# Attention in one batch element per core: the p times v visits and the transposition of the partial sums move by one step

## The edit

The visit of four key tiles is made at steps 0 and 4 of a head in place of steps 1 and 5, on the same tiles. The ring of exp tiles has five slots in place of six. TensorE's transposition of the partial sums, and VectorE's reduction and reciprocal behind it, move from step 1 to step 0; on TensorE the transposition stands behind the visit and the chain items, in the last step too, where it stood ahead of the visit. All loops end one step sooner, and the remaining output items of the last step go ahead of its visit.

```diff
-    LAG = 2
-    PF = 6
+    PF = 5
@@ scalar, vector
-            for s in range(TILES + 2):
+            for s in range(TILES + 1):
@@ vector
-                if t == 1 and 1 <= hd < HEADS - 1:
-                    read_k(("qk", hd + 1, 1))
-                    read_q(("qk", hd + 1, 1))
-                if hd and t == 1:
+                if hd and t == 0:
                     dve.wait_ge(part_turned, hd)
                     nc.vector.tensor_reduce(den[:], ps_m[0:BLOCKS, 0:P].rearrange("c (b k) -> c k b", k=BLOCK), AX_X,
                                             ALU.add).then_inc(den_done, 1)
...
                     nc.vector.reciprocal(inv_row[:], den[:]).then_inc(inv_copied, 1)
+                if t == 1 and 1 <= hd < HEADS - 1:
+                    read_k(("qk", hd + 1, 1))
+                    read_q(("qk", hd + 1, 1))
@@ tensor: next_max
-                    wait(pe, den_done, hd - 1)
+                    wait(pe, inv_copied, hd - 1)
@@ tensor: steps
-            for s in range(TILES + LAG):
+            for s in range(TILES + 1):
...
-                if hd == HEADS and t == 1:
-                    turn_part(hd)
-                if s > LAG + 1 and s % VISIT == 1:
-                    for u in range(s - LAG - VISIT + 1, s - LAG + 1):
+                if s == TILES:
+                    for c, k in out_items:
+                        out_item(c, k)
+                    out_items = []
+                if s and s % VISIT == 0:
+                    for u in range(s - VISIT, s):
                         values(u)
...
-                if 0 < hd < HEADS and t == 1:
-                    turn_part(hd)
+                if hd and t == 0:
+                    pe.wait_ge(part_done, hd)
+                    nc.tensor.transpose(ps_m[0:BLOCKS, 0:P], part[:], ident[:]).then_inc(part_turned, 1)
```

More of the change, by code:

```diff
@@ L755, in turn_max @@
                 nc.tensor.transpose(ps_m[0:KT, 0:P], nmx[:], ident[:]).then_inc(max_turned, 1)
-            def turn_part(hd):
-                pe.wait_ge(part_done, hd)
-                nc.tensor.transpose(ps_m[0:BLOCKS, 0:P], part[:], ident[:]).then_inc(part_turned, 1)
             def turn_v(c):
```

## The program it belongs to

```python
def reference(x, in_proj_w, in_proj_b, out_proj_w, out_proj_b):   # x: (8, 768, 32, 32) float32
    y = group_norm(x, G=32, eps=1e-5)                              # no affine part
    xs = y.reshape(b, c, s).transpose(0, 2, 1)                     # s = 1024, c = 768
    q, k, v = split(xs @ in_proj_w.T + in_proj_b, 3)               # 12 heads of 64
    scores = einsum('bhqd,bhkd->bhqk', q, k) / sqrt(64)
    attn = softmax(scores, axis=-1)
    o = einsum('bhqk,bhkd->bhqd', attn, v)
    o = o.transpose(0, 2, 1, 3).reshape(b, s, c) @ out_proj_w.T + out_proj_b
    return x + o.transpose(0, 2, 1).reshape(b, c, h, w)
```

## The kernel as it stood

| | before |
|---|---|
| median of 2 runs | 472.23 us (471.59 to 472.87) |
| the profiled execution's own time | 471.46 us |
| its span on the slowest core | 469.0 us (cores: 467.0 to 469.0) |
| granted TensorE clock, mean of a core | 0.989 to 0.993 |
| TensorE matmuls busy | 454.2 us, 97% |
| TensorE weight loads busy (overlapping the matmuls) | 307.9 us, 66% |
| VectorE busy | 259.6 us, 55% |
| ScalarE busy | 209.8 us, 45% |
| GpSimd busy | 268.6 us, 57% |
| DMA, mean over the span | 41 GB/s |
| share of TensorE in the chain that ended last | 89% |

### Profiler output for the unedited kernel

The page is one execution under the profiler, slowest core; times in us unless marked ns, Lnnn a source line. Parts: engine busy times, 40 slices in busy tenths (PEclk is TensorE's granted clock), DMA queues, the critical chain, the costliest instruction groups (busy, mean ns, idle before and its releaser), DMA issues.

```text
span 469.0 us, 5195 instructions; the slowest of 8 cores (467.0 to 469.0 us)
## 1 busy us (share of the span) xinstructions
PE 454.2 (97%) x1960; PEld 307.9 (66%) x1960; DVE 259.6 (55%) x392; ACT 209.8 (45%) x254; POOL 268.6 (57%) x125
## 2 busy tenths in 40 slices
PE   5789999999999999999999999999999999999897
PEld 5667767657666666766675676667666665766575
DVE  3877553565565564645645655655556378431336
ACT  1426563555527436435544364374265464333110
POOL 2861187474655666645765647566456779559400
PEclk9889999999999999999999999999999999999999
DMA  7601101101100110201111001102001100011017
GB/s 214 195 1 34 35 0 34 36 22 35 57 0 2 56 35 0 58 0 28 30 34 34 24 0 58 34 0 58 0 4 55 35 10 20 28 34 58 0 22 268
DMA packets 9336, 19.38 MB, mean 41 GB/s; under 512 B 2048, under 2 KB 2272, under 8 KB 9312
## 3 DMA queue, kind: packets, MB, share of 16 engines
q1 hardware_dynamic: 9312, 19.06, 13.3%
HBM read 15.81 MB, written 3.19 MB: 41 GB/s over the span
## 4 chain that ended last, share of the span: by engine, by line
PE 89%; DVE 5%; DMA 2%; ACT 1%; POOL 1%; POOLq 1%; issue 1%; SPq 0%
PE ps_c L717 19%; PE ps_o L777 18%; PE ps_m L744 11%; PE ps_s L886 10%; PE ps_c L721 10%; PE ps_s L888 9%; PE ps_c L791 2%; PE ps_c L792 2%; PE ps_c L793 2%; DMA xy<-x_dram 2%; DVE o_all L547 2%; PE ps_c L765 1%; DVE st L523 1%; PE ps_o L717 1%; DMA qb<-max_row 1%; DVE nmx_half L580 1%
## 5 line engine op out<-in xcount | busy, mean ns | idle before, releaser
L380 POOL TENSOR_TENSOR sums<-sums,p_f 128x1024 f32<-128x1024 f32 x72 | 172.8, 2400 | 102.9 <-ACT p_f L502 100.9
L580 DVE TENSOR_REDUCE nmx_half<-ps_m 128x1 f32<-128x512 f32 x184 | 118.5, 686 | 84.3 <-PE ps_m L744 82.4
L502 ACT ACTIVATE p_f<-ps_s 128x1024 f32<-128x1024 f32 x96 | 98.5, 1026 | 132.2 <-PE ps_s L888 131.9
L777 PE MATMUL ps_o<-p_f,v 128*64 128x512 f32 x384 | 87.7, 599 | 0.0
L744 PE MATMUL ps_m<-ka,qa 128*128 128x512 f32 x184 | 64.3, 413 | 0.4
L886 PE MATMUL ps_s<-qa,ka 128*128 128x512 f32 x192 | 62.8, 408 | 0.4 <-DMA qb<-max_row 0.4
L717 PE MATMUL ps_c<-xh,wqk_h 128*128 128x512 f32 x144 | 58.5, 406 | 2.5 <-ACT xh L427 2.5
L888 PE MATMUL ps_s<-qb,kb 65*128 65x512 f32 x192 | 60.3, 395 | 0.0
L777 PEld LDWEIGHTS ps_o<-p_f,v 128*64 128x64 f32 x384 | 25.5, 137 | 49.6 <-issue 43.2
L717 PE MATMUL ps_c<-xh,wqk_l 128*128 128x512 f32 x144 | 57.1, 397 | 0.0
L721 PE MATMUL ps_c<-xl,wqk_h 128*128 128x512 f32 x144 | 56.2, 399 | 0.0
(11 more groups left out here) (160 smaller groups left out, 550.6 us busy)
## 6 DMA issues: line engine op xcount, KB each, us to landing
w_raw<-w_qk_dram SPq DMA_DIRECT2D x12, 384.0 KB, 3.1
rcp<-inv_scratch SPq DMA_DIRECT2D x24, 128.0 KB, 2.9
out_dram<-xy SPq DMA_DIRECT2D x12, 256.0 KB, 2.2
xy<-x_dram SPq DMA_DIRECT2D x5, 512.0 KB, 9.6
w_raw<-w_out_dram SPq DMA_DIRECT2D x6, 384.0 KB, 3.1
w_raw<-w_v_dram SPq DMA_DIRECT2D x4, 384.0 KB, 3.0
xy<-x_dram SPq DMA_DIRECT2D x2, 256.0 KB, 8.0
v_t<-w_v_dram SPq DMA_DIRECT2D x1, 384.0 KB, 8.6
```

Source lines behind the costliest of these rows:

```text
L380: nc.gpsimd.tensor_tensor(sums[:], p_f[:, (s - 1) % PF, :] if t == 1 else sums[:], p_f[:, s % PF, :], ALU.add).then_inc(p_sum, 1)
L502: nc.scalar.activation(p_f[:, s % PF, :], ps_s[:], ACT.Exp, scale=SCALE).then_inc(p_exp, 1)
L580: nc.vector.tensor_reduce(nmx_half[:, m, i:i + 1], bank[:, half_of(i)], AX_X, ALU.max, negate=True).then_inc(max_done, 1)
L777: last = nc.tensor.matmul(ps_o[i * D:(i + 1) * D, half_of(h)], v[:, n % 2, t, h, :], p_f[:, u % PF, half_of(i)], start=(t == 0), stop=(t = ...
```

## A guess before measuring

TensorE bounds the kernel (matmuls busy 97% of the span), so only gaps between matmuls count: 472.2 + 9.4 + 1 - 2.6 - 1.3 - 0.5 = 478.2 us, range 473.0 to 482.5; within 2% 0.83, slower 0.15, faster 0.02.

## Timing with the edit

The kernel now needs 1.5% more time.

| | before | after |
|---|---|---|
| median | 471.89 us (8 runs) | 478.68 us (9 runs) |
| ratio of after to before | | 1.0151, 95% interval 1.0128 to 1.0173 |
| span of the slowest core, profiled execution | 469.0 us | 476.2 us |
| TensorE matmuls busy | 454.2 us | 457.8 us |
| VectorE busy | 259.6 us | 259.9 us |

What follows compares the result with a forecast made beforehand.

Steps and rivals of the forecast that it cites:

- The order of VectorE's work at step 4 holds up TensorE: Steps 4 and 5, heads 1 to 9: maximum 3, normalise, maximum 4 follow the visit; TensorE stalls about 1.0 us, 9.4 in all.
- 0.26 us a head given back, because maximum 3 waits no longer: Maximum 3's matmuls, right behind the scores, wait for VectorE; this wait goes, some 0.26 us each, 2.6 us returned.
- Head 10 loses 1 us at the reads of q and k: Head 10, steps 1 and 2: no chains behind step 0, the visit over these reads is lost, estimated 1 us more.
- The tail gives 1.3 us back: At the end TensorE waits 1.3 us for the partial sums; the moved visit fills that wait.
- 0.5 us from fewer changes between kinds of matmul: On TensorE, fewer changes between matmul kinds may give back another 0.5 us.
- The strongest rival: Normalise does not hold up maximum 4 at TensorE; only the returned waits remain, 468.5 us; no chance of its own given.
- Five exp tiles suffice: Ring of exp tiles: five are enough, since each tile is used one step sooner; no time put on it.

## Looking back

### Why the prediction was right

The kernel became slower because moving a visit of 16 matmuls (3.65 us) from step 5 to step 4 took it away from between two row maxima. In each head VectorE reduces eight score tiles, maximum 0 to maximum 7, which TensorE writes one after the other into one tile of two halves; TensorE cannot write the next before VectorE has read the last. Between maximum 3 and maximum 4 VectorE also normalises the previous head for 1.40 us. The visit used to cover this work, and in the changed kernel it comes ahead of it. The number that shows it: with the two normalise instructions put ahead of maximum 3, where VectorE sits idle during the visit, and nothing else touched, the changed kernel took 470.78 us instead of 478.68, and the kernel before took 471.23 beside it.

The forecast was 478.2 us: 472.2 us before, 9.4 and 1 us lost, and 2.6, 1.3 and 0.5 us given back. The main mechanism is the one forecast. That the time was met within 0.5 us is in part luck, since misses of some terms cancel: 1.4 us of loss that no term held (0.8 in head 10, 0.6 ahead of head 1) stand against 0.3 us more given back at the tail and a kernel before that took 471.9 us and not 472.2. And heads 1 to 9 lost the 6.3 us that 9.4 less 2.6 and 0.5 says only because the kernel before had one delay of 0.5 us there on its slowest core. Step by step:

- **The order of VectorE's work at step 4 holds up TensorE.** Forecast: a stall of about 1.0 us in front of maximum 5 in heads 1 to 9, 9.4 us in all. Measured: 1.06 us in an odd head and 1.18 us in an even one, about 10 us in all. By the forecast's own times (the tile's second half wanted 3.7 us after the visit and free at 4.5) the stall would be 0.8 to 0.9 us; in the trace TensorE wanted it 0.1 us earlier, and some 0.15 us more went by between the tile's coming free and the chain behind. The kernel before with only this visit moved lost as much from its first to its last step as the changed kernel (389.4 us against 380.6, medians of eight cores) and took 482.14 us; the changed kernel with only this visit put back took 469.63 us. So this half of the change carries the loss, and the other half none.
- **0.26 us a head given back, because maximum 3 waits no longer, 2.6 us in all.** The sum holds, the story behind it only in part. Steps 4 and 5 grew by 0.79 or 0.92 us a head, as 1.06 or 1.18 less 0.26 says. But nine heads had this wait and not ten, and it was 3.7 of the 9.4 us of weight-load idle, less than the half that the forecast took. And the 0.26 us are no gain of the new order: with normalise out of the way they came back at maximum 5, where a pair of matmuls took 0.91 us instead of 0.62, and that kernel took 470.78 us where 468.2 was expected. They belong to any two maxima with only the scores between them. The visit can hide one such place, and it merely changed which. Of the 1.06 us, about 0.8 us are therefore normalise and 0.26 us this.
- **Head 10 loses 1 us at the reads of q and k.** Mis-sized for the head. Its steps 0 to 2 lost 0.94 us, as forecast: TensorE waited for the exponential in front of step 2's scores and for q in front of the first maximum, both of which the visit at step 1 had covered. But its steps 4 and 5 lost another 0.87 us, and with normalise moved ahead they still lost 0.81. In this head the visit had also separated maximum 4 from maximum 5, whose pair now takes 0.91 us instead of 0.62, and step 4's output products from VectorE's adding of them, for which TensorE now waits. How the rest divides was read from the trace and not isolated by a run.
- **The tail gives 1.3 us back.** Measured 1.6 us: the kernels were 8.73 us apart at the last step's start and 7.15 at the end. The transposition of the partial sums found its input 1.6 us before it came to it. With the first visit and the transposition moved alone, the kernel reached its last step at the same time as the kernel before and was 1.6 us shorter at the end.
- **0.5 us from fewer changes between kinds of matmul.** Steps 0 to 2 of a middle head became 0.08 us shorter, 0.7 us over nine heads. That this is the cause was only argued.
- **The strongest rival, that normalise finds a gap elsewhere and the time falls to 468.5 us,** did not happen, since VectorE does its list in order: it stood idle for 3.88 us through the visit with normalise two places down its list. (The forecast's own terms without the stall add up to 468.8 us.) When normalise was put there by hand, the time was still 2.3 us above the 468.5, for the most part because of the second point, and of head 10.
- **Five exp tiles suffice.** In the changed kernel ScalarE's idle time in front of the exponentials ends on the scores for 167.2 of 167.5 us, and its trace shows no wait for a free slot. The margin is thin: with normalise moved ahead, one exponential waited 1.0 us for GpSimd to read a slot.

The page "Perfetto Trace Analysis" of the Trainium skill, section Optimization Strategy, says that one gap repeating on the engine that should be saturated can mean that there is too little SBUF or PSUM for the next tile. Here the gap repeats in nine heads on TensorE and does end on a PSUM tile that is not yet free, but no memory had to be added: two instructions in another order removed 7.9 us. The same section's advice, to find the instruction whose semaphore ends the gap and let it start sooner, is what this trace bears out.

### What to carry to other kernels

When a long block of the busiest engine's work is moved, list what every other engine did under its cover at the old place and what stands at the head of their queues at the new one: an in-order engine that waits for the block's follower cannot use the block, however much other work it has. Move such independent work ahead of that wait together with the block. Here this repaired the loss but brought no gain (470.78 against 471.23 us, a difference within the noise). And a change of two halves can be a gain and a loss in one: the half at steps 0 and 1 alone was worth 0.4%, the half at steps 4 and 5 alone cost 2.3%. The fastest kernel measured, 469.63 us, takes the first half only.

### What the runs showed of the hardware

With only the second visit moved, TensorE stood idle for 2.0 us at the tail in front of the transposition, on all eight cores. On core 0 the granted clock then was 0.72 over the next 6 us, a mix of the two levels (1.2 and 2.4 GHz), and the visit took 5.35 us in place of 3.65. On core 3 the visit took 5.35 us too, at 0.79 in the same stretch; on the other six it took 3.65, and on core 1 the clock stayed at 1.00. Here core 0 and then core 1, three stretches of 6 us (window us, length, busy us and instructions of TensorE, its weight loads, VectorE, ScalarE and GpSimd, granted clock, DMA share, GB/s):

```profile
445.00:451.00 6.00, 3.97 (x19) 2.84 (x19) 3.39 (x4) 0.00 (x0) 2.77 (x2) 1.00 0.00 0
451.00:457.00 6.00, 6.00 (x20) 2.11 (x17) 0.47 (x2) 0.00 (x0) 0.00 (x0) 0.72 0.16 44
457.00:463.00 6.00, 6.00 (x28) 4.94 (x28) 3.49 (x5) 1.26 (x2) 0.00 (x0) 1.00 0.00 0
```

```profile
445.00:451.00 6.00, 4.81 (x22) 3.60 (x20) 2.46 (x3) 1.03 (x1) 4.08 (x2) 1.00 0.00 0
451.00:457.00 6.00, 5.16 (x23) 2.30 (x24) 1.76 (x4) 0.00 (x0) 0.00 (x0) 1.00 0.12 44
457.00:463.00 6.00, 6.00 (x28) 4.97 (x27) 3.12 (x5) 1.26 (x2) 0.00 (x0) 1.00 0.00 1
```

So one program with one wait kept its clock on six cores and lost it on two. The idle time of 1.35 us at the same place in the kernel before left the clock at 1.00 on all eight.

The slower visit is not the whole of what made core 0 the last. It began its last step 1.3 us before core 1, and its TensorE was done 0.4 us after (475.36 and 474.97 us): that is the 1.7 us of the visit. But core 0 ended at 481.3 us and core 1 at 478.4. The other 2.5 us lie in the output transfers at the end. From issue to landing they take 2.0 to 2.4 us in the kernel before; the slowest took 4.7 us on core 0, and 4.8 us on core 5, whose visit had kept its clock. What made them slow was not looked into. These lines give the shortest, the median and the longest, on core 0 and on core 1:

```profile
DMA to landing us min/median/max: 2.0/2.2/4.7
DMA to landing us min/median/max: 2.1/2.2/2.3
```
